# A graph network's tile sums: all 25 tiles by float32 matmuls, none by split products

## What was changed

All 25 tiles of a slot are summed by float32 matmuls into one sum in PSUM, by the function that the far path used already. The cut of seven tiles' products, the copy of the upper part, the subtraction that makes the lower part, their buffers and their five semaphores are taken out. In place of the copy of the lower sum and the join, one ScalarE copy brings the sum to SBUF.

```diff
--- before.py
+++ after.py
@@ -21,7 +21,6 @@
 BANKS = 4
 SLOTS = 5
 PAIR = 2
-CUT = 7
 QUAD = 4
 PARTS = (slice(0, 5), slice(5, 9))
 HALF = 5
@@ -90,8 +89,6 @@
 
 
         cut_room = sb("cut_room", [P, ROOM, SUB * NODE_P])
-        xcut = cut_room[:].rearrange("p a b -> p (a b)")[:, 0:CUT * (D + FD)].rearrange("p (a b) -> p a b", b=D + FD)
-        xparts = sb("xparts", [P, CUT, 2, D + FD], F32R)
         xg = [sb(f"xg{u}", [P, TILES, D]) for u in range(SLOTS)]
         key = [sb(f"key{i}", [P, PICKED, P], I16) for i in range(KEYS)]
 
@@ -156,7 +153,6 @@
         eps = sb("eps", [P, 1])
 
         z = sb("z", [WIN, D + FD])
-        z_lower = sb("z_lower", [WIN, D + FD])
         zT = sb("zT", [P, QUAD, WIN])
         zxT = sb("zxT", [D, QUAD, WIN])
         low_p = col_i[:, 0:G].bitcast(F32)
@@ -190,7 +186,6 @@
         assert QUAD * WIN <= 512
         p_z = bank[0][0:WIN, 0:D + FD]
         p_agg = bank[2][0:D, 0:QUAD * WIN].rearrange("d (q w) -> d q w", w=WIN)
-        p_parts = bank[0][0:WIN, 0:2 * (D + FD)]
         p_zT, p_zxT = bank[1][:, 0:WIN], bank[1][0:D, WIN:2 * WIN]
         p_sel = [bank[3 + i][:, 0:SELW] for i in range(BANKS)]
         p_t = [bank[i][0:NODE_P, 0:SUB * D].rearrange("p (m d) -> p m d", d=D) for i in range(TURNS)]
@@ -249,11 +244,7 @@
         s_hot = sem("onehot_ready")
         s_prod = sem("products_ready")
         s_seg = sem("segments_summed")
-        s_cut = sem("products_cut")
-        s_upper = sem("upper_parts_set")
-        s_lower = sem("lower_parts_set")
-        s_zl = sem("lower_sums_copied")
-        s_z = sem("sums_joined")
+        s_z = sem("sums_copied")
         s_T = sem("sums_transposed")
         s_zT = sem("transposed_copied")
         s_mm = sem("messages_ready")
@@ -647,28 +638,6 @@
                 dve.wait_ge(s_seg, k + CREDIT - 1)
                 products(xp[k % PAIR], xg[u][:], p_ea[k % PAIR]).then_inc(s_prod, 1)
 
-            def cut_upper(layer, b, u):
-
-                k = layer * G + b * SLOTS + u
-                dve.wait_ge(s_xc, k + 1)
-                dve.wait_ge(s_prod, k + (1 + CREDIT))
-                nc.vector.tensor_scalar(xcut.bitcast(I32), xp[k % PAIR][:, 0:CUT, :].bitcast(I32), -(1 << 12), None,
-                                        ALU.bitwise_and).then_inc(s_cut, 1)
-
-            def take_lower(layer, b, u):
-
-                k = layer * G + b * SLOTS + u
-                dve.wait_ge(s_cut, k + 1)
-                dve.wait_ge(s_seg, k + CREDIT)
-                nc.vector.tensor_tensor(xparts[:, :, 1, :], xp[k % PAIR][:, 0:CUT, :], xcut,
-                                        ALU.subtract).then_inc(s_lower, 1)
-
-            def join(k):
-
-
-                dve.wait_ge(s_zl, k + 1)
-                nc.vector.tensor_tensor(z[:], z_lower[:], p_z, ALU.add).then_inc(s_z, 1)
-
             def add(layer, b, u):
                 k = layer * G + b * SLOTS + u
                 base = dve.value_load(base_i[0:1, bass.ds(b * SLOTS + u, 1)], min_val=0, max_val=N - 1)
@@ -702,13 +671,9 @@
                     for u in range(SLOTS):
                         another = not (last and u == SLOTS - 1)
                         multiply(layer, b, u)
-                        if not (first and u == 0):
-                            join(layer * G + b * SLOTS + u - 1)
                         if another:
                             copy_features(layer, b, u + 1)
                             take_picks(layer, b, u + 1, 0)
-                        cut_upper(layer, b, u)
-                        take_lower(layer, b, u)
                         if another:
                             compare_targets(layer, b, u + 1)
                             take_picks(layer, b, u + 1, 1)
@@ -716,7 +681,6 @@
                             set_masks(layer, b, u + 2)
                         if not (first and u == 0) and ends_quad(b * SLOTS + u - 1):
                             add_quad(layer, b * SLOTS + u - 1)
-                join(layer * G + (G - 1))
                 add_quad(layer, G - 1)
 
                 dve.wait_ge(s_add, layer * G + (G + CREDIT))
@@ -832,15 +796,10 @@
 
             normed(0)
 
-            def copy_lower(k):
+            def copy_segments_of(k):
 
                 act.wait_ge(s_seg, k + (1 + CREDIT))
-                nc.scalar.activation(z_lower[:], p_parts[:, D + FD:], ACT.Copy).then_inc(s_zl, 1)
-
-            def copy_upper(k):
-
-                act.wait_ge(s_cut, k + 1)
-                nc.scalar.activation(xparts[:, :, 0, :], xcut, ACT.Copy).then_inc(s_upper, 1)
+                nc.scalar.activation(z[:], p_z, ACT.Copy).then_inc(s_z, 1)
 
             def copy_transposed(s_trans, count, s_copied, place=0):
                 act.wait_ge(s_trans, count)
@@ -900,15 +859,14 @@
                     for u in range(SLOTS):
                         k = layer * G + b * SLOTS + u
                         if not (first and u == 0):
-                            copy_lower(k - 1)
+                            copy_segments_of(k - 1)
                         copy_rows(layer, b, u)
                         if not (first and u == 0):
                             copy_sums(layer, b * SLOTS + u - 1)
-                        copy_upper(k)
                         if not (last and u >= SLOTS - 2):
                             compare_keys(layer, b, u + 2, 0)
                             compare_keys(layer, b, u + 2, 1)
-                copy_lower(layer * G + (G - 1))
+                copy_segments_of(layer * G + (G - 1))
                 copy_sums(layer, G - 1)
                 far = farthest(act)
                 with act.If(far > WIN - 1):
@@ -980,18 +938,6 @@
             root_products(0)
 
             def sum_tiles(products, onehots):
-
-
-                for j in (*range(CUT - 1), *range(CUT, TILES), CUT - 1):
-                    ends = dict(start=j == 0, stop=j == CUT - 1)
-                    if j < CUT:
-                        last = nc.tensor.matmul(p_parts, onehots[:, j, :],
-                                                xparts[:, j, :, :].rearrange("p a b -> p (a b)"), **ends)
-                    else:
-                        nc.tensor.matmul(p_z, onehots[:, j, :].bitcast(F32), products[:, j, :], **ends)
-                return last
-
-            def sum_tiles_far(products, onehots):
                 for j in range(TILES):
                     last = nc.tensor.matmul(p_z, onehots[:, j, :].bitcast(F32), products[:, j, :],
                                             start=j == 0, stop=j == TILES - 1)
@@ -1015,7 +961,7 @@
                     with pe.Fori(0, FAR) as w:
                         m = (layer * G + g) * FAR + w
                         pe.wait_ge(s_fhot, m + 1)
-                        sum_tiles_far(xp[0], hot[0]).then_inc(s_fseg, 1)
+                        sum_tiles(xp[0], hot[0]).then_inc(s_fseg, 1)
                         pe.wait_ge(s_fz, m + 1)
                         transpose_sums().then_inc(s_fT, 1)
                         pe.wait_ge(s_fzT, m + 1)
@@ -1072,8 +1018,6 @@
                         pe.wait_ge(s_hot, k + 1)
                         pe.wait_ge(s_xc, k + 1)
                         pe.wait_ge(s_prod, k + (1 + CREDIT))
-                        pe.wait_ge(s_upper, k + 1)
-                        pe.wait_ge(s_lower, k + 1)
                         sum_tiles(xp[k % PAIR], hot[k % PAIR]).then_inc(s_seg, 1)
                 transposes_of(layer * G + (G - 1))
                 messages_of(layer, G - 1)
```

## The program it belongs to

```python
def _nnconv(x, src, dst, edge_attr, ew, eb, rw, rb):
    W = (edge_attr @ ew + eb).reshape(edge_attr.shape[0], x.shape[1], rw.shape[1])
    xj = x[src]
    msg = jnp.einsum('ei,eio->eo', xj, W)
    agg = jax.ops.segment_sum(msg, dst, num_segments=x.shape[0])
    return agg + x @ rw + rb
...
for i in range(N_LAYERS - 1):
    h = _nnconv(h, src, dst, edge_attr, edge_w[i], edge_b[i], root_w[i], root_b[i])
    h = _batchnorm(h, bn_gamma[i], bn_beta[i])
    h = jax.nn.relu(h)
h = _nnconv(h, src, dst, edge_attr, edge_w[-1], edge_b[-1], root_w[-1], root_b[-1])
h = jax.nn.relu(h)
return h @ pred_w + pred_b
...
h = jnp.maximum(_layernorm(x, axis=-1), 0.0)
x = x + _L0_gnn_ref(h, edge_index, ...)
```

## Where the time went without the edit

| | before |
|---|---|
| time, median of 3 | 11552.45 us |
| the profiled execution's own time | 11596.33 us |
| its span | 11594.3 us |
| TensorE matmul busy | 8818.7 us (76%), 44926 instructions |
| TensorE weight load busy | 8050.8 us (69%), 44926 instructions |
| VectorE busy | 6986.5 us (60%) |
| ScalarE busy | 5042.8 us (43%) |
| GpSimd busy | 5854.6 us (50%) |
| chain that ended last | PE 69%, issue 25%, ACT 2%, DVE 1% |
| of it L1035 / L991 / L988 | 40% / 22% / 4% |
| granted TensorE clock, mean | 0.827 |
| VectorE, mean of one of 375: cut L655, subtraction L663, join L670 | 695, 1208, 301 ns |
| ScalarE, mean of one of 375: upper copy L843, lower copy L838 | 1048, 292 ns |

### One profiled run, no edit

One profiled execution on the slowest core, in us unless ns is written; L12 is line 12 of the kernel. 1 busy time (PEld: TensorE's weight loads), 2 busy tenths in 40 slices (PEclk: granted clock), 3 DMA queues, 4 the chain that ended last, 5 costly groups with the idle time before them and its releaser, 6 DMA issues.

```text
span 11594.3 us, 122061 instructions
## 1 busy us (share of the span) xinstructions
PE 8818.7 (76%) x44926; PEld 8050.8 (69%) x44926; DVE 6986.5 (60%) x7407; ACT 5042.8 (43%) x8079; POOL 5854.6 (50%) x6010
## 2 busy tenths in 40 slices
PE   4777777777777677777777777777777777777777
PEld 3776776777777577777777677756777776777777
DVE  4665665666666565666666566655666655666665
ACT  3444444444444444444444444444444444444444
POOL 3555555555555355555555555534555545555552
PEclk7888888888888688888888888878888888888887
DMA  3111111111111111111111111110111111111110
GB/s 29 19 19 19 18 19 18 19 19 19 19 19 19 16 20 19 19 19 19 19 19 18 19 19 18 19 18 17 19 19 19 18 19 18 19 19 19 18 19 17
DMA packets 497075, 219.23 MB, mean 19 GB/s; under 512 B 303728, under 2 KB 447728, under 8 KB 496478
## 3 DMA queue, kind: packets, MB, share of 16 engines
q1 hardware_dynamic: 255300, 159.40, 5.6%
q0 software_dynamic: 192000, 49.54, 5.0%
q10 hardware_dynamic: 49178, 2.46, 0.5%
HBM read 207.43 MB, written 3.49 MB: 18 GB/s over the span
## 4 chain that ended last, share of the span: by engine, by line
PE 69%; issue 25%; another core or an unknown queue 2%; ACT 2%; DVE 1%; ACTq 0%; DVEq 0%
PE bank L1035 40%; PE bank L991 22%; PE bank L988 4%; PE bank L978 1%; PE bank L1007 1%; PE bank L1008 1%; ACT xparts L843 0%; PE bank L1093 0%; PE bank L1002 0%; PE bank L1105 0%; ACT distance L879 0%; ACT low_hot L883 0%; PE bank L1001 0%; DVE spread L631 0%
## 5 line engine op out<-in xcount | busy, mean ns | idle before, releaser
L439 POOL DMA_INDIRECT xg<-node_table,idx x6000 | 5853.8, 976 | 5596.9 <-DMA ea<-in_edge_attr 2949.5
L1035 PE MATMUL bank<-nodes,low_hot 128*128 128x400 f32 x27000 | 5476.0, 361 | 508.2 <-issue 381.8
L1035 PEld LDWEIGHTS bank<-nodes,low_hot 128*128 128x128 f32 x27000 | 5191.7, 200 | 690.8 <-issue 620.5
L991 PE MATMUL bank<-xp,hot 128*112 128x144 f32 x13500 | 2617.2, 342 | 1770.4 <-issue 1758.9
L631 DVE TENSOR_TENSOR spread<-mask,bank 128x400 f32<-128x400 uint8 x3375 | 1834.2, 568 | 3365.8 <-remote 1676.6
L991 PEld LDWEIGHTS bank<-xp,hot 128*112 128x112 f32 x13500 | 2268.2, 218 | 2085.9 <-issue 2083.3
L879 ACT ACTIVATE distance<-key,low_id 128x640 bf16<-128x640 int16 (+1 forms) x3000 | 2073.7, 761 | 1368.3 <-remote 1331.4
L883 ACT ACTIVATE low_hot<-distance,one 128x640 fp32r<-128x640 bf16 (+1 forms) x3000 | 2068.0, 760 | 0.0
L636 DVE TENSOR_REDUCE xg<-spread 128x80 f32<-128x2000 f32 x750 | 1521.0, 2028 | 25.6
L586 DVE TENSOR_TENSOR xp<-xg,bank 128x3200 f32<-128x3200 f32 x375 | 1304.8, 3480 | 18.9 <-issue 17.0
L843 ACT ACTIVATE xparts<-cut_room 128x1008 fp32r<-128x1008 f32 x375 | 393.2, 1048 | 1899.2 <-issue 1192.0
(11 more groups left out here) (104 smaller groups left out, 1476.4 us busy)
## 6 DMA issues: line engine op xcount, KB each, us to landing
key<-edge_keys SPq DMA_DIRECT2D x375, 288.0 KB
xg<-node_table,idx POOLq DMA_INDIRECT x6000
ea<-in_edge_attr SPq DMA_DIRECT2D x375, 64.0 KB
ea<-in_edge_attr SPq DMA_DIRECT2D x375, 36.0 KB
idx<-in_src SPq DMA_DIRECT2D x375, 8.0 KB
node_table<-rows SPq DMA_DIRECT2D x3, 781.2 KB
xp<-node_table SPq DMA_DIRECT2D x9, 192.0 KB
xp<-in_x SPq DMA_DIRECT2D x2, 781.2 KB
```

Source lines behind the costliest of these rows:

```text
L439: pool.indirect_dma_start(out=xg[u][:, j, :], out_offset=None, in_=table[:, :], in_offset=bass.IndirectOffsetOnAxis(ap=idx[u][:, j:j + 1], ...
L991: nc.tensor.matmul(p_z, onehots[:, j, :].bitcast(F32), products[:, j, :], **ends)
L1035: last = nc.tensor.matmul(p_sel[t % BANKS], low_hot[:, f, t, :], nodes[i][:, f, :, :].rearrange("p d f -> p (d f)"), start=(f, i) == (0, 1 ...
```

## Expected

The prediction took TensorE to bound the kernel, with 69% of the chain that ended last and 25% its own "issue" idle time. 420 - 85 + 140 = +475 us on 11552 gave about 12030 us, range 11850 to 12280.

## Measured

Change in run time: +4.4%.

The changed kernel takes 12073.56 us (median of 10 runs, 12065.18 to 12089.06), the kernel before 11573.43 us in the same comparison (10 runs, 11511.22 to 11602.74): 1.0439 times, 95% interval 1.0421 to 1.0457, or 500 us more. The forecast was 12030 us.

A forecast was written before the change was run, and what follows sets the result against it.

The forecast's parts named there:

- Seven more records at the same price each: TensorE's sums: a record costs the same in either form, seven more a slot at 0.16 us over 375 slots, 420 us.
- TensorE's idle time grows by 6%, as its records do, 140 us: TensorE's 2338 us marked "issue", mostly in float32 sums, grow as records per slot go from 115 to 122: +140 us.
- Taking work from VectorE and ScalarE gains the waits, 85 us: Cut, subtraction, join and upper copy leave engines that are not the limit; only TensorE's waits go, about 85 us.
- The way to not slower: TensorE's idle gaps ignore its load and hold the added records: near 11470 us; faster 0.03, within 0.5% 0.04.

## Afterwards

### Why the prediction was right in its time and wrong in a step

The time was right: 12030 us forecast, 12073.56 us measured. That was luck: two errors in the sum cancelled each other. Below, a slot is 25 tiles of 128 edges, of which the kernel has 375; the split work is the cut and the subtraction on VectorE and the upper copy on ScalarE; and the runs stand on three chips, so each is given as a ratio to the kernel before, or beside a run on its own chip.

**Main cause.** The 500 us have two sources of like size. One is TensorE's added work: seven more matmul records a slot. The other is that VectorE's subtraction, which the change took out, had held up GpSimd's gathers once a slot, and the gathers, when they run undisturbed, stall TensorE for longer. With the split work left out and TensorE's matmuls unchanged, the kernel became 1.67% slower than the one before (11564.61 us against 11367.86); the changed kernel is 4.39% slower, so the other 2.7% go to the seven records (with the join, which that kernel kept). In the other order, with the split work kept beside 25 float32 tiles, the records cost 2.0% and the loss of the split work the other 2.4 points. With the subtraction alone put back into the changed kernel, its result unused, it took 11748.25 us instead of 12050.35, 2.6 points, and its idle time marked "issue" fell by 275 us. So the subtraction's part is shown, and no other part of the split work is needed for it.

**Seven more records at the same price each: right in the count and the equal price, too high in the price.** A split tile of 288 columns and each of the two records of a float32 tile were said to take the same time, 0.16 us. The profile after has 2625 more matmuls. Two kernels without the split work, one with 44 float32 records a slot and one with 36 and 7 split ones, took 11567.03 and 11564.61 us on one chip. With three tiles left out of the changed kernel's sum a record came to 0.14 us, and by the difference of 4.39% and 1.67% to 0.0272 x 11573 / 2625 = 0.12 us, the idle time that comes with it included. In the other order, with the split work in both kernels, it is 0.0202 x 11573 / 2625 = 0.09 us. All lie under the forecast's 0.16 us, which has no idle time in it: the term was 420 us and is 230 to 360 us by these orders, about 320 us in the one used above.

**TensorE's idle time grows by 6%, as its records do, 140 us: wrong in its reason.** It grew by 219 us (2338 to 2557 us), but it does not follow the records. In three kernels on one chip it was 2459 us with 44 records a slot and no split work, 2419 us with 43 and no split work, and 2163 us with 50 and the split work. It comes from the gathers: with half of them left out, the same matmuls of the sums had 20.7 us of idle time in all, the mean clock rose from 0.83 to 0.98, and the kernel took 7978.19 us, 0.70 of the kernel before. The Trainium skill (Runtime: NRT & Kernel Launch, "Instruction fetch mechanics") says that each engine prefetches its instructions in order and that this is mostly hidden; the trace agrees, as the kernel with half of the gathers has all 47551 matmuls and only 17.6 us marked "issue" in its sums. In the changed kernel, too, no packet moved on the queues that load instructions in one idle stretch of 8.9 us and the 7 us before it.

**Taking work from VectorE and ScalarE gains the waits, 85 us: wrong, and the step that failed.** The waits are gone, but with the split work left out and TensorE's matmuls unchanged the net is a loss of 197 us. The prediction treated an engine off the critical path as free. VectorE's subtraction reads two operands in SBUF, and one gather that met it took 1.56 us instead of 0.95. The Trainium skill (SBUF — State Buffer, "SBUF: two separate sides") says that VectorE and GpSimd share a pair of ports as an exclusive lock, for a VectorE instruction with two SBUF inputs too, against a GpSimd one that reads SBUF. The trace agrees: all 53 gathers of over 1.1 us in 1500 us overlap the subtraction, and none of 772 is that long once it is out. That the shared ports are the reason was not tested. The hold-up was a help here: a pause of 0.29 us a slot made by GpSimd itself took the changed kernel from 12050.35 to 11852.0 us, with 158 us less idle time marked "issue".

**The way to not slower: half true.** The prediction's strongest case against itself was that the idle stretches do not depend on TensorE's load, so that the added records run inside them. The stretches do follow the gathers' time and not the records. But in one of them TensorE issued only seven records in 8.9 us, and the last 33 of the slot's 50 ran after it; the added ones come on top, at the 0.09 to 0.14 us each given above.

**What stays open.** Why gathers stop TensorE is not settled. VectorE and ScalarE stand still in the same stretch (7.18 and 9.85 us of idle time, ended by a releaser that the profile does not know), so it is not TensorE alone. The stretch begins about 13 us after a slot's first gather and is absent with eight gathers of 9.7 us. That looks like a backlog that undisturbed gathers build up and a pause thins; this was argued from these times and not shown. Open too is the 0.6% that the cut and the upper copy alone gave the changed kernel (11974.12 us against 12050.35): its idle time marked "issue" did not fall (2591 us against 2549).

### What to carry to other kernels

Idle time of an engine marked "issue" that waits for no semaphore can belong to another engine's DMA traffic: lay it against the timeline of the gathers before a price per instruction is put on it. Work taken off an engine that isn't the bottleneck is not free to remove, if it held up something that disturbs the bottleneck; look in the rows of the other engines for a mean that would change (here a gather's 976 against 946 ns). And a right total does not show that its terms were right: here 560 us of forecast cost (420 and 140) stood for about 320, and 85 us of forecast gain for a loss of 197.

### What the runs showed of the hardware that was not expected

- Sixteen gathers of 128 rows, one every 1.25 us, leave TensorE idle for 2557 / 375 = 6.8 us a slot; eight of them leave next to nothing (20.7 us in all the sums). Leaving out half of the gathers took 33% off the changed kernel (1.0439 to 0.7012 of the kernel before).
- Behind one idle stretch the granted clock had a mean of 0.64 over 6.00 us of full work (1.2 GHz for most of it, by the mean), and 1.00 (2.4 GHz) over the 5.90 us after that.
- Slowing the gathers by 0.29 us a slot sped up the changed kernel by 0.53 us a slot (12050.35 to 11852.0 us).
